# First layer of an eight-layer stack: the cluster check after three batches, and the next attention's context keys and values multiplied around it

**Trace summary.** One profiled execution on the slowest core, in us unless ns is written; L12 is line 12 of the kernel. 1 busy time (PEld: TensorE's weight loads), 2 busy tenths in 40 slices (PEclk: granted clock), 3 DMA queues, 4 the chain that ended last, 5 costly groups with the idle time before them and its releaser, 6 DMA issues.

```text
span 432.5 us, 5413 instructions; the slowest of 8 cores (426.1 to 432.5 us)
## 1 busy us (share of the span) xinstructions
PE 357.9 (83%) x1807; PEld 235.6 (54%) x1807; DVE 222.0 (51%) x662; ACT 137.7 (32%) x377; POOL 99.2 (23%) x134
## 2 busy tenths in 40 slices
PE   0698962777999999985978999999879963899986
PEld 0487830454676666642535555555436732577864
DVE  4648553245434544344352344434177887348783
ACT  2464320113232232320112112122236820467760
POOL 2130000001110011100013111111035870067771
PEclk9999985598999999999799999999898995569995
DMA  7980020165799999995153998777555600000000
GB/s 197 268 307 4 2 97 7 48 195 110 154 256 247 247 245 279 263 268 145 59 167 45 306 335 259 211 218 226 151 145 184 212 2 0 0 2 3 2 2 24
DMA packets 20745, 63.67 MB, mean 147 GB/s; under 512 B 2906, under 2 KB 3802, under 8 KB 20712
## 3 DMA queue, kind: packets, MB, share of 16 engines
q1 hardware_dynamic: 18808, 57.76, 43.8%
q0 software_dynamic: 1904, 5.51, 8.0%
HBM read 68.50 MB, written 0.26 MB: 159 GB/s over the span
## 4 chain that ended last, share of the span: by engine, by line
PE 71%; DVE 11%; POOL 5%; ACT 4%; issue 4%; DMA 3%; SPq 2%; DVEq 0%; ACTq 0%
PE bank L1077 13%; PE bank L983 12%; PE bank L1009 8%; PE bank L1656 5%; PE bank L1066 4%; PE bank L653 3%; POOL sb_weights_low L228 3%; PE bank L1041 3%; PE bank L1670 2%; PE bank L1022 2%; PE bank L1642 2%; PE bank L642 2%; DMA sb_l_ctx_twice<-in_ctx 2%; DMA sb_weights<-in_a_w 1%; DVE sb_ln_stats L110 1%
## 5 line engine op out<-in xcount | busy, mean ns | idle before, releaser
L983 PE MATMUL bank<-sb_weights,sb_x_normed_turned 128*128 128x512 f32 x128 | 63.9, 630 | 1.4 <-ACT sb_x_normed_turned L311 1.4
L1077 PE MATMUL bank<-sb_weights,sb_heads 128*128 128x512 f32 x128 | 59.6, 608 | 0.8 <-DVE sb_heads L971 0.8
L800 POOL TENSOR_TENSOR sb_probs<-sb_probs,sb_a_rtotal 128x256 f32<-128x256 f32 (+1 forms) x16 | 10.7, 672 | 209.2 <-DVE sb_a_rtotal L962 209.2
L1077 PEld LDWEIGHTS bank<-sb_weights,sb_heads 128*128 128x128 f32 x128 | 23.7, 196 | 25.5 <-issue 23.4
L983 PEld LDWEIGHTS bank<-sb_weights,sb_x_normed_turned 128*128 128x128 f32 x128 | 23.9, 203 | 22.0 <-issue 19.9
L847 ACT ACTIVATE sb_qT<-bank 128x512 f32<-128x512 f32 x16 | 9.6, 597 | 73.3 <-PE bank L1022 73.3
L228 POOL TENSOR_TENSOR sb_weights_low<-sb_weights,sb_weights_high 128x384 fp32r<-128x384 f32 (+2 forms) x18 | 27.1, 1531 | 17.3 <-ACT sb_weights_high L220 17.2
L1009 PE MATMUL bank<-sb_weights,sb_a_kvT 128*128 128x256 f32 x128 | 28.9, 379 | 0.0
L1009 PEld LDWEIGHTS bank<-sb_weights,sb_a_kvT 128*128 128x128 f32 x128 | 24.2, 190 | 6.2 <-issue 3.3
L1590 DVE SCALAR_TENSOR_TENSOR sb_f_gate_up<-bank,sb_f_scales,sb_f_gate_up 128x128 f32<-128x128 f32 x56 | 19.4, 346 | 15.5 <-ACT sb_f_gate_up L1535 9.5
L971 DVE COPY sb_heads<-bank 128x512 f32<-128x512 f32 x16 | 11.0, 687 | 30.8 <-PE bank L1066 30.8
(11 more groups left out here) (267 smaller groups left out, 681.2 us busy)
## 6 DMA issues: line engine op xcount, KB each, us to landing
sb_weights<-in_a_w SPq DMA_DIRECT2D x80, 512.0 KB, 7.1
sb_f_w<-in_f_w POOLq DMA_DIRECT2D x7, 768.0 KB, 12.4
sb_weights<-in_f_down SPq DMA_DIRECT2D x5, 512.0 KB, 5.8
sb_weights<-in_f_gate SPq DMA_DIRECT2D x4, 512.0 KB, 4.3
sb_weights<-in_f_up SPq DMA_DIRECT2D x4, 512.0 KB, 5.2
sb_l_x_twice<-in_x SPq DMA_DIRECT2D x4, 256.0 KB, 5.2
sb_l_ctx_twice<-in_ctx SPq DMA_DIRECT2D x4, 256.0 KB, 5.9
sb_weights<-in_c_w SPq DMA_DIRECT2D x2, 512.0 KB, 8.6
```

The lines of the kernel that those rows point to most:

```text
L800: return eng.tensor_tensor(prob[:, j, :], prob[:, j, :], rt[:, j].unsqueeze(2).broadcast_to([P, 2, KEYS]), ALU.mult)
L983: last = pe.matmul(q_ps[g][:, :], m.xT[:, k, :], w[:, i * D:(i + 1) * D], start=(k == 0), stop=(k == KT - 1))
L1077: last = pe.matmul(y_ps[:, :], o[:, h, :, :].rearrange("p b r -> p (b r)"), w[:, c], start=(g == 0 and h == 0), stop=(g == G - 1 and h == ...
```

**Starting point.**

| | before |
|---|---|
| median of 3 runs | 435.02 us (434.83 to 435.12) |
| span of the profiled execution, slowest core | 432.5 us |
| spans of the 8 cores | 426.1 to 432.5 us |
| TensorE matmul busy | 357.9 us (83%) |
| VectorE, ScalarE, GpSimd busy | 222.0, 137.7, 99.2 us |
| chain that ended last | PE 71%, DVE 11%, POOL 5%, ACT 4%, issue 4%, DMA 3% |
| L1009 (keys and values, both attentions) | 128 records, 28.9 us busy, mean 379 ns |
| L983 (queries) | 128 records, 63.9 us busy, mean 630 ns |

**Task.**

```python
x = x + _L0_xattn_ref(ctx, _layernorm(x), ctx)   # plain attention, no weights
x = x + _L0_ffn_ref(_layernorm(x), weight, bias, centroids, assignments)
x = x + _L1_xattn_ref(_layernorm(x), ctx, Wq, Wk, Wv, Wo, q_norm_w, k_norm_w)
...
# L0 ffn: 64 clusters; a row hits a cluster where
#   softmax(10 * x @ centroids.T) > 0.01
# an output column counts if ANY of all the 1024 rows hits the cluster that owns it,
# and an output row counts if that row hits some cluster.
# L1 xattn: keys and values come from concat([ctx, latents]), 64 + 64 of them per batch;
#   8 groups of 4 query heads share a key head and a value head of 128; RMS norm of q and k.
```

**Patch.** The check comes after three batches and not four (tile 1 has one batch, so 12 steps). The own rows get their dense product by the row hits alone, and are normed ahead of the branch; the column hits and the norm are done again inside the branch only. The context rows of the next attention are multiplied by the key and value weights of all 8 groups at once, both batches as one 128-row block: six groups in the first layer's end, two at the start of the attention. In the attention each group then multiplies one 128-row block of latent rows. The key and value weights of that attention (4 MB) leave the ring and go to the memory of the last layer's weights, whose loads move to the second attention (rotary). The context keys are normed and turned in two halves of four groups.

```diff
-    BUFFERS = 2 * BATCHES
+    BUFFERS = BATCHES + 1
+    TILES = NT + 1
+    slots = lambda t: range(2 * t, 2 * t + BATCHES - t) if t < 2 else range(2 * t - 1, 2 * t + 1)
...
-    first = [("norm", (0, 1)), ("split", 0), ("norm", (1, BUFFERS)), ("split", 1)]
-    first += attend(0, 2 * STEPS, {s: [step] for s, step in tails.items()})
-    first += [*tail(1)[:2], ("dense", 0), *tail(1)[2:], ("check", 1)]
+    tails = {7: [("onorm", 0)], 8: [("oturn", 0)], 9: [("scales", 0)], 10: [("rows", 0), ("xturn", 0)]}
+    first = [("norm", (0, 1)), ("split", 0), ("norm", (1, 3)), ("split", 1)]
+    first += attend(0, steps(1).stop, tails)
+    first += [("dots", 0), ("onorm", 1), ("hits", 0), ("oturn", 1), ("scales", 1), ("rows", 1), ("dense", 0), ("context", 0), ("xturn", 1),
+              ("count", 0), ("context", 1), ("add_dense", 0), ("dots", 1), ("context", 2), ("hits", 1), ("count", 1), ("context", 3),
+              ("check", 1), ("own_rows", 0), ("context", 4), ("context", 5)]
...
+        def add_dense(_):
+            ve.wait_ge(s_dense, 1)
+            order.link(ve.scalar_tensor_tensor(own[:, :], dense_ps[:, :], qsel[:, 0:1], x_rows[0][:, :], ALU.mult, ALU.add))
+            row_statistics(m, ve, order, own[:, :])
+        def own_rows(_):
+            row_scales(m, ve, order)
+            ve.wait_ge(s_turn, steps(1).stop)
+            scaled_rows(m, ve, m.xn[:, :], own[:, :]).then_inc(m.s_xn, 1)
...
-        further(ve, parts, 2)
-        ve.tensor_copy(chitb[:, :], chit[:, 0:1].to_broadcast([NC, P])).then_inc(s_chitb, 1)
-        after.link(ve.tensor_tensor(colsel[:, :], xT_ps[:, :], dense_sb[:, :], ALU.mult))
-        after.link(ve.tensor_tensor(own[:, :], own[:, :], colsel[:, :], ALU.add))
-        normalise(m, ve, after, m.xn[:, :], own[:, :]).then_inc(m.s_xn, 1)
+        further(ve, parts, 2, after=add_selected)
...
+    def context_tensor(pe, g):
+        pair, at = g // 2, g % 2 * KV
+        kv_loaded(pe, g)
+        for k in range(KT):
+            last = pe.matmul(pair_ps[pair][:, at:at + KV], m.ctxT_own[:, k, :], wkv[:, g * PIECE + k * KV:g * PIECE + (k + 1) * KV],
+                             start=(k == 0), stop=(k == KT - 1))
...
+    if not rotary:
+        schedule = [norm, ("context", 6), *schedule, ("context", 7)]
...
-            for b in range(1 if rotary else BATCHES):
-                for k in range(KT):
-                    rows = m.ctxT_own[:, k, :] if rotary else kvT[:, k, b, :, :].rearrange("p s r -> p (s r)")
-                    last = pe.matmul(kv_ps[:, b * KV:(b + 1) * KV], rows, w[:, k * KV:(k + 1) * KV], start=(k == 0), stop=(k == KT - 1))
+            for k in range(KT):
+                rows = m.ctxT_own[:, k, :] if rotary else swapped[:, k, :, :].rearrange("p b r -> p (b r)")
+                last = pe.matmul(kv_ps[:, 0:KV], rows, w[:, k * KV:(k + 1) * KV], start=(k == 0), stop=(k == KT - 1))
...
-        beside_latent.beside, beside_latent.vector_early = beside_gpsimd, rotary.vector_early
+        def beside_gpsimd(pool, g):
+            if g == 0:
+                quantised.clear(pool)
+                pool.wait_ge(m.group_sems["kv"], GROUPS)
+            if g < QT // 2:
+                quantised.load_weights(pool, g)
+        beside.beside = beside_gpsimd
```

More of the change, by code:

```diff
@@ L329, in context_and_clusters @@
     STEPS = BATCHES * KT
-    BUFFERS = 2 * BATCHES
+    BUFFERS = BATCHES + 1
+    TILES = NT + 1
+    AGAIN = 14
+    slots = lambda t: range(2 * t, 2 * t + BATCHES - t) if t < 2 else range(2 * t - 1, 2 * t + 1)
+    steps = lambda t: range(slots(t).start * KT, slots(t).stop * KT)
+    rows_of = lambda t: C * len(slots(t))
+    source = lambda t: min(t, 1) if t < 2 else t - 1
+    batch = lambda n: n if n <= 2 else n - 1
     x_rows = [m.sb(f"l0_x_rows_{u}", [P, D]) for u in range(2)]
@@ L404, in context_and_clusters @@
     ph.sync = sync
-    tails = {7: ("onorm", 0), 8: ("oturn", 0), 9: ("scales", 0), 10: ("rows", 0), 11: ("xturn", 0), 12: ("dots", 0), 13: ("hits", 0), 14: ("count", 0)}
     def attend(s0, s1, beside):
-        steps = [("scores", s) for s in range(s0, s0 + SB)]
+        out = [("scores", s) for s in range(s0, s0 + SB)]
         for s in range(s0, s1 + 1):
-            steps += [("turn", s)] if s < s1 else []
-            steps += [("values", s - 1)] + beside.get(s - 1, []) if s > s0 else []
-            steps += [("scores", s + SB)] if s + SB < s1 else []
+            out += [("turn", s)] if s < s1 else []
+            out += [("values", s - 1)] + beside.get(s - 1, []) if s > s0 else []
+            out += [("scores", s + SB)] if s + SB < s1 else []
@@ L424, in more @@
[L424 to L432, removed]
-        with eng.If(missing > 0):
-            run(more(j), parts)
-            if j + 1 < NT:
-                further(eng, parts, j + 1)
+                out += [("split", (s + SB) // KT + 2)]
@@ new lines, in attend @@
+        return out
+    tail = lambda t: [(step, t) for step in ("onorm", "oturn", "scales", "rows", "xturn", "dots", "hits", "count")]
+    tails = {7: [("onorm", 0)], 8: [("oturn", 0)], 9: [("scales", 0)], 10: [("rows", 0), ("xturn", 0)]}
[4 more added lines that the diff above has]
+              ("check", 1), ("own_rows", 0), ("context", 4), ("context", 5)]
@@ new lines, in more, with further @@
+    def more(t):
+        out = [("load", t), ("load_rows", t)] + [("norm", (n, n + 1)) for n in slots(t)] + [("split", n) for n in slots(t)]
+        return out + attend(steps(t).start, steps(t).stop, {}) + tail(t) + ([("check", t)] if t + 1 < TILES else [])
+    def further(eng, parts, t, before=lambda: None, after=lambda: None):
+        eng.wait_ge(s_flag, t - 1)
+        missing = eng.value_load(flag[0:1, t - 1:t])
+        with eng.If(missing > 0):
+            before()
+            run(more(t), parts)
+            if t + 1 < TILES:
+                further(eng, parts, t + 1)
+            after()
@@ L451, in gpsimd, with load, rows_again @@
         pool.iota(mine[:, :], [[0, 1]], base=0, channel_multiplier=1).then_inc(s_iota, 1)
-        further(pool, parts, 2)
+        further(pool, parts, 2, after=lambda: pool.wait_ge(s_again, AGAIN))
     ph.gpsimd = gpsimd
     def scalar(act):
[L456 to L459, removed]
+        def load(t):
+            for n in slots(t):
+                load_x(act, n)
+                load_ctx(act, n)
+        def rows_again(t):
+            load_rows(act, t)
         def split(n):
@@ L472, in scores @@
             u = s % SB
+            t = next(t for t in range(TILES) if s in steps(t))
+            at = s - steps(t).start
             act.wait_ge(s_nb, s + 1)
@@ L551, in turn, with onorm @@
                 ve.tensor_copy(pT[1][:, :, :], pT_ps[1][:, :].rearrange("p (k n) -> p k n", k=KT)).then_inc(s_pT[1], 1)
[L553 to L559, removed]
+        def onorm(t):
+            if t >= 1:
+                ve.wait_ge(s_oT, t)
+            ve.wait_ge(s_exp, steps(t).stop)
+            order.link(ve.reciprocal(rt[:, 0:len(steps(t))], tot[:, t % 2, 0:len(steps(t))]))
+            ve.wait_ge(s_val, steps(t).stop)
+            for b in range(len(slots(t))):
                 c = slice(b * C, (b + 1) * C)
@@ L601, in check, with rows, dots @@
-        def check(j):
+        def rows(t):
+            if t:
+                ve.wait_ge(s_x2t, t)
+            scaled_rows(m, ve, xn2[:, :], x_rows[min(t, 1)][:, :]).then_inc(s_xn2, 1)
+        def dots(t):
+            r, u = rows_of(t), t % 2
+            ve.wait_ge(s_dot, t + 1)
+            order.link(ve.tensor_reduce(dmx[0:r, u:u + 1], tail_ps(t)[0:r, 0:NC], AX.X, ALU.max))
+            ve.tensor_scalar(hits[0:r, u, :], tail_ps(t)[0:r, 0:NC], dmx[0:r, u:u + 1], None, ALU.subtract).then_inc(s_shift, 1)
@@ new lines, in own_rows, with add_selected @@
+        def own_rows(_):
+            row_scales(m, ve, order)
+            ve.wait_ge(s_turn, steps(1).stop)
+            scaled_rows(m, ve, m.xn[:, :], own[:, :]).then_inc(m.s_xn, 1)
+        def add_selected():
+            ve.tensor_copy(chitb[:, :], chit[:, 0:1].to_broadcast([NC, P])).then_inc(s_chitb, 1)
+            ve.wait_ge(s_col, 1)
+            ve.wait_ge(s_densec, 1)
+            again = Order(ve, s_again)
+            again.link(ve.tensor_tensor(dense_sb[:, :], xT_ps(0)[:, :], dense_sb[:, :], ALU.mult))
+            again.link(ve.tensor_tensor(own[:, :], x_rows[0][:, :], dense_sb[:, :], ALU.add))
+            normalise(m, ve, again, m.xn[:, :], own[:, :]).then_inc(s_again, 1)
+            assert again.count + 1 == AGAIN
@@ L607, in vector @@
         parts = dict(norm=norm, split=split, scores=scores, turn=turn, onorm=onorm, oturn=oturn, scales=scales, rows=rows, dots=dots,
-                     hits=row_hits, count=count, check=check, dense=owners)
+                     hits=row_hits, count=count, check=check, dense=owners, add_dense=add_dense, own_rows=own_rows,
+                     context=lambda g: beside.context_vector(ve, g))
         run(first, parts)
-        further(ve, parts, 2)
```

(86 more changed lines are left out.)

307 lines of the change are left out of this document (176 added, 131 removed).

**Forecast.** In the first two of three touched stretches TensorE and the waits around it were taken to set the pace. The terms 7.5 - 3 + 3.9 + 1.5 + 8 - 3 gave 14.9 us saved, so 420.0 us, range 412 to 429.

**After the run.** The edit saved 1.3% of the run time.

| | before | changed |
|---|---|---|
| median of 4 runs each | 434.92 us (434.34 to 435.12) | 435.35 us (427.57 to 442.83) |
| ratio to before | | 0.9869, 95% interval 0.9832 to 0.9907 |
| profiled execution, slowest core | span 432.5 us | time 427.57 us, span 425.8 us |

The changed kernel is 1.3% faster, 5.7 us by the ratio (0.9869 x 434.92 = 429.2 us).

A forecast was written before the change was run, and what follows sets the result against it.

The forecast's parts named there:

- Four steps fewer: First layer, values of step 0 to step 15: four steps of 2.0 us each go, saving about 7.5 us.
- The tail up to the check: First layer's end: six context blocks of 1.7 us go in, some filling waits, the others lengthening the chain by 3 us.
- Behind the check: From the branch's issue time to the first query product: 3.9 us saved of 12.8 us.
- Its two terms: Branch to first query product: column product, adds and norm leave, about 7.3 us; two context blocks precede TensorE's branch, 3.4 us.
- The clock: First queries of the first attention: busier TensorE keeps its clock up for part of them, saving 1.5 us of 6.4.
- The first attention: Six steady groups save 1.35 us each, 8 us; at the start about 3.5 us saved and 3.5 us paid.
- The second attention: Sharing DMA with the last layer's weights, its shorter groups see some waits for weights come back: 3 us lost.
- The other side: After three batches one core misses an owned cluster and pays some 45 us, ending near 465 us; chance of slower 0.11.

**Why the prediction was right in direction and wrong in size.**

The forecast was 420 us (412 to 429) and faster; measured was 1.3% faster by the ratio, 429.2 us, and a plain median of 435.35 us. The direction held, by the first layer alone. Of the 14.9 us forecast 5.7 came.

**The main cause.** Only 5.7 us came since the part of the change that multiplies the context keys and values elsewhere won nothing up to the end of the first attention and cost 7.5 us in the second, through DMA. With the first layer's part of the change alone (and no context block moved) the kernel took 421.5 and 423.8 us, some 12 us under before and 6 us under the full change. In the medians of the cores it ended the first attention at 184.7 us, the full change at 184.8 us; the second attention then took 104.6 us there and 112.1 us in the full change.

**Four steps fewer, 7.5 us.** Right in the total, and in part by luck: the last values end 8.3 us earlier (51.7 to 43.4). But 1.5 us of it are an earlier first values product (18.7 us, 20.3 before), which the prediction did not have. The row of steps itself is 6.5 us shorter (24.7, 31.2 before), and it also lost the first tile's dots, hits and count, which now stand behind it.

**The tail up to the check, charged with 3 us.** This is the step that failed most. It took 23.4 us, not 13.6: 9.8 us more. The prediction let some of the six context blocks, 1.7 us each, fill waits of TensorE and charged 3 us for the others, without a row for that split. But each pair of blocks also has a ScalarE copy and a VectorE copy behind it, and those stand in the program order ahead of the steps that the check waits for. VectorE took up the second tile's dots 2.5 us after they were ready, and the missing count 3.3 us after the hits. With all blocks taken out of the first layer the tail was 15.2 us, so 8.2 of the 9.8 us are theirs. A part of that is the clock: the fourth block took 2.36 us (granted clock 0.79) and the last two 5.76 us (0.63), at 1.73 us a block of the forecast. The remaining 1.6 us (2.3 with the first layer's part alone, 15.9 us) come without any block, from work that this tail did not carry before. The chain has three candidates: the first tile's dots, which ran between the steps before and now put 2.4 us between the last values and the scaling of the second tile's output; the dense product with its bias, 5.8 us in the chain, where TensorE did it under VectorE's norm before; and the dense add with its statistics, 1.9 us of VectorE. Against them stands a second tile of half the rows. None was tried alone, so the split stays open. Moved all behind the branch, where nothing hides them, the six blocks cost only 0.6 us more in all, within what the cores differ by. With the check ahead of four of the blocks the check came 5.3 us earlier and the queries 1.9 us.

**Behind the check, 3.9 us saved.** Right in size (13.6 to 9.1 us, 4.5 saved). Its two terms held as well: with the first layer's part alone, without blocks, 7.4 us were saved (6.2 us; 7.3 forecast), and the last two blocks took back 2.9 (3.4 forecast). How they took it back was misread: the prediction had TensorE's branch begin behind them. In the trace TensorE turned the rows at 72.65 us with no gap behind its last block. It was ScalarE that came late: it copied the last block, waited 2.2 us at its own branch and then copied the turned rows. The Trainium skill ("Runtime: NRT & Kernel Launch", section "Instruction fetch mechanics") says that a taken branch to a target outside the fetched window stops an engine until that page is fetched. Passing over the long nested block here is such a jump if it is built as one, which is argued and not shown. The waits in the chains at this place, 1.7 to 3.7 us with nothing else to wait for, agree with that; no run here shows the fetch itself.

**The clock, 1.5 us.** Right in kind, low in size: the first queries took 3.70 us (granted clock 1.00) and not 6.37 (0.58), 2.7 us less. With the first layer's part alone, where no block runs ahead of them, they took 6.44 again (0.57).

**The first attention, 8 us in the steady part and nothing at its start.** Low: the whole stretch gave 11.8 us (121.0 to 109.2), the clock's 2.7 us included. The period came out as forecast, 11.95 us for 13.33. On the slowest cores the stretch from the first query product to the first output projection was 5.0 us shorter, where 1.5 had been forecast for clock and start together; the rest of the attention gave 6.7, where 8 had been forecast.

**The second attention, charged with 3 us.** That the shared DMA would cost time was right; the size and the place were not: 7.6 us. The prediction looked for waits in the groups of the steady part, and most of those kept their 11.8 us at a DMA share of 1.03. The loss lies at the start, which the prediction did not look at. The ring has run down there: the pieces of the first output projection are issued only behind a row of small tables, and while they fly the last layer's transfers share the DMA engines. It took 27.7 us instead of 23.4 from the first query to the first output projection, of which TensorE stood still for 4.4 us, and a first half projection at the lower clock (3.47 us at 0.56, for 1.98 us at 1.00). On all eight cores TensorE stood still there for 3.1 to 7.8 us, and for 0.5 at most before. The kernel before with these transfers moved and nothing else lost 9.1 us in that attention and was 2.35% slower; the changed kernel with them behind the ring's last group had it at 103.5 us (and paid 17.2 us in the gated feed-forward, whose own weights then came late). The Trainium skill ("DMA: Bandwidth & Descriptors", section "Issuing engines are not separate DMA queues") says that transfers of all issuing engines end on the same 16 DMA engines and interleave. The trace agrees: a ring piece took 15.9 us to land with the others beside it, 5.6 without.

**The other side.** The prediction's way to a slower kernel, some 45 us for a core that misses a cluster after three batches, did not come: the body of the branch was entered on no core, and no trace has a stretch of further tiles.

Sum of what was measured, medians of the cores: -8.3 + 9.8 - 4.5 - 11.8 + 7.6 = -7.2 us, and +0.3 in the ranked linear layer makes -6.9; the profiled span fell by 6.7 us. Set beside the forecast, the tail took 6.8 us more than charged and the second attention 4.6 more, while the steps, the stretch behind the check and the first attention with its clock gave 3.7 more than forecast (24.6 for 20.9).

**What to carry to other kernels.**

Idle time of one engine is room for work only if the copies that empty its results also fit the program order of the other engines; count a block together with its copies, and look at what stands behind them. Work moved into a gap is worth what the same work costs outside every gap, less what it does to the chain: one run with it placed behind everything tells (here 0.6 us for blocks of 10.3 us). Before transfers are moved, look for the place where a ring has run down, not at the mean DMA share of the steady part.

**What the hardware showed that was not expected.**

While seven transfers of 768 KB on GpSimd's queue were in flight close together, all DMA of the core moved 138 to 263 GB/s (issued at the end of the first attention) and 176 to 260 GB/s (issued at the end of the second). In the first of these the rate rose to 305 to 391 GB/s when they had landed. Issued all at once they took 28.9 and 31.3 us in the median to land, 14.0 us when issued one in a group. The DMA share read about 1.0 at the low rate and at the high one, so the share alone doesn't tell how much more can be moved.

The transfers of GpSimd's queue held the DMA engines about twice as long for a byte. From the page of the kernel before (packets, MB, share of the 16 engines; `hardware_dynamic` carries SyncE's transfers, `software_dynamic` GpSimd's):
```profile
q1 hardware_dynamic: 18808, 57.76, 43.8%
q0 software_dynamic: 1904, 5.51, 8.0%
```
Over the span of 432.5 us that is 3.3 us of all 16 engines for a MB of the first kind and 6.3 us for one of the second, with packets of about the same size (3.1 and 2.9 KB). From 218 to 300 us of the changed kernel the GpSimd queue moved 5.23 MB of 21.02 and took 39.0% of the engines, so the 5.5 MB weigh more beside the ring than their bytes say.

TensorE showed no gap at a branch when 5.8 us of products were queued ahead of it, where ScalarE at the same branch, with its last copy just done, showed 2.2 us. With nothing queued ahead (all blocks behind the branch) TensorE began 1.65 us after the rows that it needed were ready.
